# Expert outputs scattered to token rows block by block, read back with three plain transfers, and the result stored by two queues

**Profile.** The page is one execution under the profiler, slowest core; times in us unless marked ns, Lnnn a source line. Parts: engine busy times, 40 slices in busy tenths (PEclk is TensorE's granted clock), DMA queues, the critical chain, the costliest instruction groups (busy, mean ns, idle before and its releaser), DMA issues.

```text
span 1360.6 us, 20621 instructions
## 1 busy us (share of the span) xinstructions
PE 1178.5 (87%) x6888; PEld 978.0 (72%) x6888; DVE 748.3 (55%) x1318; ACT 545.0 (40%) x1151; POOL 198.2 (15%) x86
## 2 busy tenths in 40 slices
PE   2599999999999989989799997999899994878770
PEld 1487878787878876656378886888899993667560
DVE  5845363535353458888956764121244545877852
ACT  1233343434343538888845231122322222454530
POOL 1002020202020020000012210000000002666733
PEclk9999999999999989999999998999899995999985
DMA  6241010101000201120313110131201115888836
GB/s 162 99 163 36 0 35 0 35 0 35 0 0 0 69 29 64 44 79 28 114 43 111 60 38 23 59 92 47 82 9 68 49 52 182 296 289 302 291 113 175
DMA packets 87547, 114.73 MB, mean 84 GB/s; under 512 B 5550, under 2 KB 74740, under 8 KB 87241
## 3 DMA queue, kind: packets, MB, share of 16 engines
q1 hardware_dynamic: 80993, 94.29, 21.2%
q10 hardware_dynamic: 3544, 11.19, 2.1%
q0 software_dynamic: 2960, 8.62, 2.0%
HBM read 91.53 MB, written 22.54 MB: 84 GB/s over the span
## 4 chain that ended last, share of the span: by engine, by line
PE 76%; DVE 9%; issue 5%; ACT 5%; DMA 2%; SPq 1%; POOL 1%; ACTq 1%; DVEq 0%; POOLq 0%
PE PS L1555 15%; PE PS L1780 10%; PE PS L1818 9%; PE PS L1798 9%; PE PS L1761 5%; PE PS L1743 5%; PE PS L1632 4%; PE PS L1879 3%; PE PS L1582 3%; PE PS L1605 2%; PE PS L1622 2%; ACT w12h L966 2%; DVE w12l L1455 2%; DVE qbias L1278 1%; PE PS L1834 1%
## 5 line engine op out<-in xcount | busy, mean ns | idle before, releaser
L1555 PE MATMUL PS<-XTh,wh 128*128 128x512 f32 (+1 forms) x324 | 120.7, 373 | 3.3 <-DVE wl L1131 3.3
L1366 DVE TENSOR_SCALAR ohk<-plus,ekey 128x500 bf16<-128x500 f16 x350 | 107.7, 346 | 27.8 <-PE PS L1761 18.9
L1555 PE MATMUL PS<-XTh,wl 128*128 128x512 f32 (+1 forms) x324 | 119.3, 368 | 0.0
L1555 PE MATMUL PS<-XTl,wh 128*128 128x512 f32 (+1 forms) x324 | 119.3, 368 | 0.0
L1455 DVE TENSOR_TENSOR w12l<-w12raw,w12h 128x3072 fp32r<-128x3072 f32 x17 | 90.4, 5316 | 22.2 <-ACT w12h L966 22.2
L699 POOL DMA_INDIRECT xg<-xn_scratch,tok x17 | 47.7, 2806 | 364.8 <-DVE tok L1198 347.1
L1761 PE MATMUL PS<-ohk,ohl 128*128 128x500 bf16 x350 | 85.6, 380 | 10.9 <-DVE ohk L1366 5.9
L1818 PE MATMUL PS<-w2h,hth 128*125 128x384 f32 x240 | 83.2, 347 | 4.8 <-DVE htl L1413 4.8
L1818 PE MATMUL PS<-w2l,hth 128*125 128x384 f32 x240 | 82.1, 342 | 0.0
L1818 PE MATMUL PS<-w2h,htl 128*125 128x384 f32 x240 | 82.0, 342 | 0.0
L902 ACT ACTIVATE ohl<-dist,ones 128x128 bf16<-128x128 bf16 x200 | 69.7, 393 | 21.8 <-PE PS L1761 20.5
(11 more groups left out here) (314 smaller groups left out, 2854.7 us busy)
## 6 DMA issues: line engine op xcount, KB each, us to landing
w12raw<-in_L_ffn_w_dram SPq DMA_DIRECT2D x34, 768.0 KB, 7.2
w3raw<-in_L_ffn_w_dram SPq DMA_DIRECT2D x17, 768.0 KB, 8.7
w1raw<-in_L_gnn_W_dram SPq DMA_DIRECT2D x12, 384.0 KB, 3.8
w2raw<-in_L_gnn_W_dram SPq DMA_DIRECT2D x8, 576.0 KB, 5.1
xt_scratch<-XTh ACTq DMA_DIRECT2D x1, 3750.0 KB, 12.5
xt_scratch<-XTl ACTq DMA_DIRECT2D x1, 3750.0 KB, 21.1
res_scratch<-rows SPq DMA_DIRECT2D x10, 375.0 KB
msg<-in_x_dram SPq DMA_DIRECT2D x6, 625.0 KB
```

Of the source, the lines that this page charges most:

```text
L1366: nc.vector.tensor_scalar(ohk[:, u, :], plus[:, 0:BLK * DB], ekey[:, bass.ds(tile + u, 1)], float(-BLK * DB * b), ALU.subtract, ALU.is_equ ...
L1555: ins = nc.tensor.matmul(where[:, 0:c1 - c0], w[:, n, k, :], xt[:, k, c0:c1], start=(k == 0 and w is wh and xt is XTh), stop=(k == K - 1 a ...
```

**Starting point.**

| | us |
|---|---|
| time, median of 3 runs (lowest to highest) | 1361.55 (1361.08 to 1364.64) |
| the profiled execution, its own time | 1362.36 |
| its span in the trace | 1360.6 |
| PE busy / DVE busy / ACT busy / POOL busy | 1178.5 / 748.3 / 545.0 / 198.2 |
| granted TensorE clock, mean | 0.954 of full speed |

**Task.**

```python
xn = _layernorm(x)
x = x + gnn(xn, edge_index, ...) + mix(xn, Wq, Wk, Wv, Wo, proj)
x = x + ffn(_layernorm(x), router_w, router_b, w1, w2, w3)

def ffn(hidden_states, router_w, router_b, w1, w2, w3):    # 1250 x 768, 8 experts, hidden 256
    route = softmax(hidden_states @ router_w + router_b, axis=2)
    max_prob = max(route, axis=2).reshape(-1, 1)
    max_ind = argmax(route, axis=2).reshape(-1)
    x = hidden_states.reshape(-1, h)
    out = zeros_like(x)
    for e in range(8):
        mask = (max_ind == e)[:, None]
        xe = where(mask, x, 0.0)
        oe = silu(xe @ w1[e]) * (xe @ w2[e]) @ w3[e]
        out = out + where(mask, oe, 0.0)
    return (out.astype(bfloat16) * max_prob).reshape(s, b, h)
```

**Modification.** The scratch tensor is now in token order: rows 0 to 1249 are the tokens', and rows behind them take the empty slots. `home` holds, for each slot of each block, the row that it belongs to; the routing computes it from the same matmul that gives `tok`, with token numbers counted from one so that zero marks an empty slot. GpSimd scatters each block's `yb` to those rows with an indirect transfer (`scatter`), instead of the plain store by ScalarE's queue; in GpSimd's loop the subtraction `w3l` of block n now stands ahead of the gather of block n+2, and the scatter of block n-1 stands behind it. At the end SyncE reads the token rows back with three plain transfers (2, 3 and 5 blocks) in place of the ten gathers. The 112-partition part of an output block is still stored by SyncE; the part of 13 partitions is issued by ScalarE.

```diff
-        idxy = const("idxy", [128, BLK], I32)
+        home = const("home", [128, SB], I32)
+        spare = const("spare", [128, SB], F32)
+        lost = const("lost", [128, SB], F32)
...
-        y_d = nc.dram_tensor("expert_out_scratch", (SLOTS, D), BF16).ap()
+        y_d = nc.dram_tensor("expert_out_scratch", (N + SLOTS, D), BF16).ap()
...
# SyncE
             load_down(SB - 1, 0)
+            for i in range(2):
+                sp.wait_ge(s_ys[i], 16 * (SB // 2 + 1 - i))
+            YG = ((0, 2), (2, PAIRS), (PAIRS, BLK))
+            for i, (b0, b1) in enumerate(YG):
+                sp.dma_start(yg[0:P, b0:b1], blocks(y_d[0:N])[:, b0:b1]).then_inc(s_yg[i], 16)
             for b in range(BLK):
                 sp.wait_ge(s_fin, b + 1)
                 sp.dma_start(out_b[0:112, b], x1[0:112, :, b]).then_inc(s_out, 16)
-                sp.dma_start(out_b[112:P, b], x1[112:P, :, b]).then_inc(s_out, 16)
...
# GpSimd
+            nc.gpsimd.iota(spare[:], [[128, SB]], base=N + 1, channel_multiplier=1, ...)
-            nc.gpsimd.iota(tokid[:], [[P, BLK]], base=0, channel_multiplier=1, ...)
+            nc.gpsimd.iota(tokid[:], [[P, BLK]], base=1, channel_multiplier=1, ...)
...
+            def scatter(n):
+                pool.wait_ge(s_yb, n + 1)
+                nc.gpsimd.indirect_dma_start(out=y_d, out_offset=bass.IndirectOffsetOnAxis(ap=home[:, n:n + 1], axis=0),
+                                             in_=yb[:, n % 2, :], in_offset=None).then_inc(s_ys[n % 2], 16)
             gather(0)
             gather(1)
+            pool.wait_ge(s_tok, 2)
             for n in range(SB):
-                u = n % 2
-                gather(n + 2)
                 pool.wait_ge(s_f3h, n + 1)
-                nc.gpsimd.tensor_tensor(w3l[u][:], w3raw[u][:], w3h[u][:].bitcast(F32), ALU.subtract).then_inc(s_f3, 1)
-            for i in range(2):
-                pool.wait_ge(s_ys[i], 16 * (SB // 2 + 2 - i))
-            for b in range(BLK):
-                nc.gpsimd.indirect_dma_start(out=yg[0:P, b, :], out_offset=None, in_=y_d,
-                                             in_offset=bass.IndirectOffsetOnAxis(ap=idxy[0:P, b:b + 1], axis=0)).then_inc(s_g[b // PAIRS], 16)
+                nc.gpsimd.tensor_tensor(w3l[n % 2][:], w3raw[n % 2][:], w3h[n % 2][:].bitcast(F32), ALU.subtract).then_inc(s_f3, 1)
+                gather(n + 2)
+                if n >= 1:
+                    scatter(n - 1)
+            scatter(SB - 1)
# ScalarE
             def expert_out(n, u, i):
                 act.wait_ge(s_y, n + 3)
-                act.wait_ge(s_ys[u], i * 16 + 16)
+                if not (isinstance(i, int) and i == 0):
+                    act.wait_ge(s_ys[u], i * 16)
                 for c in range(2):
                     ins = nc.scalar.activation(yb[:, u, HALF * c:HALF * c + HALF], bank(4 + c)[:, 0:HALF], ACT.Copy)
                 ins.then_inc(s_yb, 1)
-                act.wait_ge(s_yb, n + 1)
-                act.dma_start(y_d.rearrange("(b p) d -> p b d", p=128)[:, bass.ds(n, 1), :], yb[:, u:u + 1, :]).then_inc(s_ys[u], 16)
...
+            for b in range(BLK):
+                act.wait_ge(s_fin, b + 1)
+                act.dma_start(out_b[112:P, b], x1[112:P, :, b]).then_inc(s_out, 16)
# VectorE, routing
-                chain(nc.vector.tensor_copy(idxy[0:P], pos[0:P]))
...
-                nc.vector.tensor_copy(tok[:], bank(7)[:, 0:SB]).then_inc(s_tok, 1)
+                nc.vector.tensor_scalar(tok[:], bank(7)[:, 0:SB], -1.0, 0.0, ALU.add, ALU.max).then_inc(s_tok, 1)
+                chain(nc.vector.scalar_tensor_tensor(out=lost[:], in0=bank(7)[:, 0:SB], scalar=0.0, in1=spare[:], op0=ALU.is_equal, op1=ALU.mult))
+                nc.vector.scalar_tensor_tensor(out=home[:], in0=bank(7)[:, 0:SB], scalar=-1.0, in1=lost[:], op0=ALU.add, op1=ALU.add).then_inc(s_tok, 1)
# VectorE, end
-                dve.wait_ge(s_g[b // PAIRS], 16 * (len(range(b // PAIRS, SB, 2)) + PAIRS))
+                dve.wait_ge(s_yg[0 if b < 2 else 1 if b < PAIRS else 2], 16)
```

More of the change, by code:

```diff
@@ L319, in build @@
         xn2_d = nc.dram_tensor("xn2_scratch", (N, D), F32).ap()
-        y_d = nc.dram_tensor("expert_out_scratch", (SLOTS, D), BF16).ap()
+        y_d = nc.dram_tensor("expert_out_scratch", (N + SLOTS, D), BF16).ap()
+        out_b = out.rearrange("(b p) (h d) -> p b h d", p=P, h=2)
         def cols_by_k(w):
@@ L465, in build @@
         s_fin = sem("s_fin")
+        s_yg = sems("s_yg", 3)
         EXACT = "the limits are sums of group counts, each between one and EG, computed just before"
@@ L518, in _ @@
                     sp.dma_start(wraw[:, n], cols_by_k(w)[:, :, bass.ds(j * 128, 128)]).then_inc(s_wl, 16)
-            sp.wait_ge(s_cst, 18)
+            sp.wait_ge(s_cst, 19)
             sp.dma_start(rw[:], router_w.rearrange("(k p) e -> p k e", p=128)).then_inc(s_rw, 16)
@@ L634, in _ @@
             load_down(SB - 1, 0)
+            for i in range(2):
[3 more added lines that the diff above has]
+                sp.dma_start(yg[0:P, b0:b1], blocks(y_d[0:N])[:, b0:b1]).then_inc(s_yg[i], 16)
             for b in range(BLK):
                 sp.wait_ge(s_fin, b + 1)
-                out_b = out.rearrange("(b p) (h d) -> p b h d", p=P, h=2)
                 sp.dma_start(out_b[0:112, b], x1[0:112, :, b]).then_inc(s_out, 16)
-                sp.dma_start(out_b[112:P, b], x1[112:P, :, b]).then_inc(s_out, 16)
             sp.wait_ge(s_out, 32 * BLK)
@@ L654, in _ @@
             nc.gpsimd.iota(down[:], [[-1, NE]], base=NE, channel_multiplier=0, allow_small_or_imprecise_dtypes=True).then_inc(s_cst, 1)
-            nc.gpsimd.iota(tokid[:], [[P, BLK]], base=0, channel_multiplier=1, allow_small_or_imprecise_dtypes=True).then_inc(s_cst, 1)
+            nc.gpsimd.iota(spare[:], [[128, SB]], base=N + 1, channel_multiplier=1, allow_small_or_imprecise_dtypes=True).then_inc(s_cst, 1)
+            nc.gpsimd.iota(tokid[:], [[P, BLK]], base=1, channel_multiplier=1, allow_small_or_imprecise_dtypes=True).then_inc(s_cst, 1)
             nc.gpsimd.memset(eps5[:], 1e-5).then_inc(s_cst, 1)
@@ L700, in gather @@
                                                  in_offset=bass.IndirectOffsetOnAxis(ap=tok[:, n:n + 1], axis=0)).then_inc(s_g[n % 2], 16)
+            def scatter(n):
+                pool.wait_ge(s_yb, n + 1)
+                nc.gpsimd.indirect_dma_start(out=y_d, out_offset=bass.IndirectOffsetOnAxis(ap=home[:, n:n + 1], axis=0),
+                                             in_=yb[:, n % 2, :], in_offset=None).then_inc(s_ys[n % 2], 16)
             gather(0)
             gather(1)
+            pool.wait_ge(s_tok, 2)
             for n in range(SB):
-                u = n % 2
+                pool.wait_ge(s_f3h, n + 1)
+                nc.gpsimd.tensor_tensor(w3l[n % 2][:], w3raw[n % 2][:], w3h[n % 2][:].bitcast(F32), ALU.subtract).then_inc(s_f3, 1)
                 gather(n + 2)
-                pool.wait_ge(s_f3h, n + 1)
-                nc.gpsimd.tensor_tensor(w3l[u][:], w3raw[u][:], w3h[u][:].bitcast(F32), ALU.subtract).then_inc(s_f3, 1)
-            for i in range(2):
-                pool.wait_ge(s_ys[i], 16 * (SB // 2 + 2 - i))
-            for b in range(BLK):
-                nc.gpsimd.indirect_dma_start(out=yg[0:P, b, :], out_offset=None, in_=y_d,
-                                             in_offset=bass.IndirectOffsetOnAxis(ap=idxy[0:P, b:b + 1], axis=0)).then_inc(s_g[b // PAIRS], 16)
+                if n >= 1:
+                    scatter(n - 1)
+            scatter(SB - 1)
         @block.scalar
@@ L721, in _ @@
             act.dma_start(tb[:], t.rearrange("(a n) -> a n", a=1).to_broadcast([128, 1])).then_inc(s_par, 16)
-            act.wait_ge(s_cst, 18)
+            act.wait_ge(s_cst, 19)
             def deviation(h):
@@ L989, in expert_out @@
                 ins.then_inc(s_yb, 1)
-                act.wait_ge(s_yb, n + 1)
-                act.dma_start(y_d.rearrange("(b p) d -> p b d", p=128)[:, bass.ds(n, 1), :], yb[:, u:u + 1, :]).then_inc(s_ys[u], 16)
-            for i in range(2):
-                act.sem_inc(s_ys[i], 16)
             def expert_turn(n, u, i, rows=True, parts=True):
@@ L1013, in _ @@
             expert_turn(1, 1, 0)
-            with act.Fori(1, SB // 2 - 1) as i:
+            for u in range(2):
+                expert_turn(2 + u, u, 1)
+            with act.Fori(2, SB // 2 - 1) as i:
                 for u in range(2):
@@ L1137, in _ @@
             dve.wait_ge(s_prd, PROJ_D)
-            dve.wait_ge(s_cst, 18)
+            dve.wait_ge(s_cst, 19)
             chain(nc.vector.memset(epsrow[:], 0.0))
@@ L1505, in _ @@
         def _(pe):
-            pe.wait_ge(s_cst, 18)
+            pe.wait_ge(s_cst, 19)
             for b in range(BLK):
```

**After the run.** The kernel needs nearly the same time, 0.49% less.

The changed kernel takes 1355.6 us, median of 6 runs (1352.19 to 1358.63), against 1362.12 before (6 runs): a ratio of 0.9951, 95% interval 0.9934 to 0.9968, or 6.5 us faster. The profiled execution took 1358.63, the longest of the six, and its span is 1356.8. The busy times moved little (PE 1171.1, DVE 752.1, ACT 543.4), but for GpSimd's: 219.8 us against 198.2.

A forecast was written before the change was run, and what follows sets the result against it. Serial gathers and one output queue bound the end: rows in DRAM near 1331, first read 3.8, combines 9.5, waits 1, stores 4 to 5, so the span ends near 1350, about 10.5 earlier; 1351.0 us expected, range 1346 to 1358.5.

The forecast's parts named there:

- the end's cost: Behind the last expert block, where no matmul runs: ten serial gathers and one output queue; span ends about 10.5 us earlier.
- 4 to 5 us from the last combine to the end: At the kernel's end: the output stores' own transfer finishes 4 to 5 us behind the last combine.
- the start of the first combine: At the end: rows in DRAM near 1331, first read about 3.8 us, so VectorE starts near 1335.
- 3 to 4 for its landing: Last scatter at the end: lands an estimated 3 to 4 us after an issue of about 1.2.
- waits for the second and third read add about 1: Among the ten final combines (9.5 us): VectorE's waits add about 1 us, so the last ends near 1345.5.
- the 3.8 us of the first read: First plain read at the end: 384 KB needs about 3.8 us, as a transfer of that size does.
- The forecast end: From the last expert block ready at 1325.68 to the span's end near 1350.
- GpSimd's extra work: In the expert turns: a scatter of 1.2 to 2 us fits into GpSimd's 2.6 left per turn; nothing counted.
- the rival of 20 us: Expert turns: scatters take 3.4 us, GpSimd sets the turn, about 1.4 over some 14 turns, 1371 us; slower 0.08.
- the two queues: Output at the end: issues split over two queues keep nearer to the combines' pace; no separate size given.

The follow-up runs named there:

- second comparison: The changed kernel, unaltered, run once more beside the kernel before: 1355.87 us, median of 12 runs, against 1362.73, ratio 0.9954.

**Why the prediction was right in its direction and its gain too large.**

**The main cause.** The kernel became 6.5 us faster (1355.6 against 1362.12; in a second comparison 1355.87 against 1362.73), where 10.5 were forecast (1351.0, with 1346 to 1358.5 as the range). What the traces show of this is that its end, from the last block's result to the end of the span, became shorter. Before, ten gathers issued one after the other stood between the last block's result and the last combine. With the scatter and three plain reads, the last group of combines starts 21.5 us behind that result instead of 23.5, and with the output's issues spread over two queues the span ends 9.8 us behind the start of that group instead of 11.4. In the traces the end shrank from 34.9 us to 31.3 and 30.9, which is over half of the gain.

**Right: what bounds the end.** The prediction put the end's cost on the serial gathers and on the one queue that issues both parts of each output block (1.58 us a block in the trace before). It had the last result ready at 1325.68 (it was at 1325.50) and 4 to 5 us from the last combine to the end (5.1: from 1351.70 to 1356.8).

**Luck: the start of the first combine.** It was forecast near 1335 and came at 1334.06, but by two errors that cancel. The scatter was put at 1.2 us for its issue and 3 to 4 for its landing, the latter from no row, so that the rows would be in DRAM near 1331; the whole took 2.54 us, and they were there at 1328.3. The first read was put at 3.8 us and took 5.7 (issued at 1328.34).

**Wrong in size: the reads.** The step that failed is "waits for the second and third read add about 1", and with it the 3.8 us of the first read. The waits added 8.1 us: VectorE stood 2.71 us before the second group and 5.38 before the third, the last combine ended at 1351.7 instead of 1345.5, and that is nearly all by which the end missed its forecast (1356.8 against 1350). The prediction took a read's rate from a transfer of 128 partitions (384 KB in 3.8 us). The reads here have 125 partitions, and while they ran alone the DMA engines were busy for 0.33 of the time once started, at 124 GB/s, with 5 or 6 packets under way at once, as if 5 of the 16 worked. By the Trainium skill, "DMA: Bandwidth & Descriptors", section "Why a DMA increments its semaphore by 16 and not by 1", a transfer runs on the largest number of engines up to 16 that divides the outer size of both sides, which is 5 for 125 and 16 for 112. The trace agrees: 5/16 is 0.31. With the reads cut into 112 and 13 partitions and all else equal, they ran at a share of 0.89 and 279 GB/s, the first combine started 3.9 us behind the first read's issue, as the 3.8 had it, the last group of combines started 12.4 us behind the last result instead of 21.5, the end fell to 22.4 us, and the kernel took 1347.0 us, 0.9912 of the time before against 0.9951 and 0.9954 uncut. The forecast end was 24.3 us (1350 less 1325.68). So with the reads cut the change is worth about what was forecast (12 us by the ratio). The reads' shape took 8.9 of the 12.5 us by which the end then shrank; of the whole time it took 5.3 to 5.7 us by the ratios.

**Right on the sum, incomplete on the way: the expert turns.** The prediction counted nothing for GpSimd's extra work, and the rival of 20 us, in which a scatter takes 3.4 us and GpSimd sets the turn, did not happen: a scatter took 1.0 to 2.0, in the median 1.4, and the turns (all expert blocks, from the first weight split to the last result) stayed at 178 us (179.5 before). Yet the prediction overlooked that w3l ahead of the gather delays the gather by about a turn. TensorE then waited 18.1 us for gathered rows, where it had not waited before; in return the waits for VectorE's `hid` fell from 18.7 to 7.7 us and TensorE's granted clock in the turns stood at 0.95 to 1.00 of full speed instead of 0.90 to 0.98 (in one trace with the same turns, that with the reads cut, it fell to 0.87). With this reordering alone put into the kernel before, the time was unchanged (ratio 1.0005, interval 0.9986 to 1.0023). With the reordering undone in the changed kernel, it took 1358.6 us instead of 1355.6 to 1355.9 (0.9989 of the time before), with turns of 182.8 us at a clock of 0.85 to 0.93; so beside the scatters the late gather is no loss.

**Right in direction, its size open: the two queues.** With the output stored by one queue again it was 11.67 us from the start of the last group of combines to the end of the span instead of 9.84, but the group started 1.1 earlier, probably because the stores were less in the reads' way. In the traces two queues are worth 0.7 to 1.1 us of the end. The times differ by more: 1358.7 us against 1355.6 and 1355.9, and 0.9995 of the time before against 0.9951 and 0.9954, which would be 5.6 to 6.0 us. Where this comes from the traces don't show.

**What stays open.** The end explains 3.6 to 4.0 of the 6.5 to 6.9 us between the medians. In the second comparison the end alone would give a ratio inside the measured interval, in the first (3.6 us, 0.9974) it lies outside 0.9934 to 0.9968, so by that trace something else helped. The remaining 2.5 to 3.3 would fit turns that are shorter on average, but the traces don't show it firmly: in four traces with the changed kernel's turns they took 175.7, 177.8, 178.6 and 181.2 us, the shortest with the clock at 1.00 throughout and the longest with it down to 0.87, against one of 179.5 before. The work ahead of the turns, which the change hardly touches, ended between 1144.3 and 1146.9 us in the eight traces, so single traces can differ by nearly as much there. The granted clock, as the mean of a whole execution, was higher with the change (0.956 and 0.955, medians of 6 and 12 runs) than before (0.946 and 0.947, of 28 and 23). But with the output by one queue it was 0.955 as well at 1358.7 us, and with the reordering alone it rose to 0.951 and the time stayed, so the clock by itself doesn't account for the rest. Why it holds in one execution and falls in another was not settled.

**What to carry to other kernels.**

Before a plain transfer is priced by another one's rate, compare their shapes: 125 partitions used about 5 of the 16 DMA engines here, and cutting 125 into 112 and 13 made the end 8.9 us shorter, where the change itself had made it 3.6 to 4.0 shorter. A DMA share near 0.3 on a stretch where the chain of waits stands on a transfer is the sign to look for. When a step is put ahead of another on an in-order engine, ask not only whether the work fits but by how much the displaced transfer starts later; here a whole turn went unseen because another wait shrank with it.

**What the runs showed of the hardware.**

Ten indirect gathers of 125 rows, issued one by one at 1.5 us each, took 21.4 us from the first issue to the last landing (1327.84 to 1349.2); three plain reads of the same rows in 125 partitions took 18.6 (1328.34 to 1346.94), and cut into 112 and 13 partitions 9.5. The last gather landed 7.14 us behind its issue, the last uncut read 17.75. A scatter of 128 rows of 1.5 KB was in DRAM 2.54 us behind the start of its issue on the idle chip. In the expert turns the granted clock stood between 0.87 and 1.00 of full speed in the kernels whose gather is late, and at 0.85 to 0.93 in the one with scatters and an early gather. With a late gather and no scatters it was 0.90 to 0.98 in one kernel, as before the change, and 0.95 to 1.00 in another, so a late gather alone doesn't settle it; which of the turns' waits brings a fall is open.
